# An earlier routing pass inside the last batches of a Mamba and MoE kernel

### Which function is being tuned?

```python
def step(h, inp):
    dA, dBu, c = inp
    h = dA * h + dBu
    y = jnp.einsum('bds,bs->bd', h, c)
    return (h, y)
...
y = ys.transpose(1, 0, 2) + x_conv * D
y = y * jax.nn.silu(z)
return y @ W_out.T
...
x = _layernorm(x + mamba(x))
logits = flat @ Wr
top_vals, top_idx = jax.lax.top_k(logits, TOP_K)
weights = jax.nn.softmax(top_vals, axis=-1)
top1 = top_idx[:, 0]
w_top1 = weights[:, 0]
h = jax.nn.gelu(jnp.einsum('td,edh->teh', flat, W1), approximate=False)
y = jnp.einsum('teh,ehd->ted', h, W2)
y_sel = jnp.take_along_axis(y, top1[:, None, None], axis=1)[:, 0, :]
x = _layernorm(x + w_top1[:, None] * y_sel)
```

### What was edited?

The turns and logits of the six groups come every one and a half slots instead of every two, two half-steps being looked at per slot; the logits of a group follow its turn by two half-steps, and ScalarE's copy stands two slots behind the slot of the turn instead of four. The choice of experts moves from slot 12 to slot 8 of the last batch, the output projection of the batch before from slots 12 and 13 to 10 and 11, the ranks from 14 to 11, its residual from 14 to 12, its statistics from 15 to 13 and its normalization from 15 to 14. The banks `CB` and `PJ` change places: the projection waits for the logits to be read out of `CB` and writes there, and the ranks write to `PJ`.

```diff
--- before.py
+++ after.py
@@ -71,16 +71,13 @@
 W2_IN = 2
 CLEAR_IN = 3
 
-TURN = 15
-TURN_EVERY = 2
-TURN_TO_LOGITS = 2
-TURN_TO_COPY = 4
-LAST_CHOOSE = 12
-LAST_RANK = 14
-LAST_OUT = 12
-LAST_RES = 14
-LAST_STAT = 15
-LAST_NORM = 15
+TURN = 30
+LAST_CHOOSE = 8
+LAST_RANK = 11
+LAST_OUT = 10
+LAST_RES = 12
+LAST_STAT = 13
+LAST_NORM = 14
 LAST_NORM_IN = 4
 ACT_NUMBERS = 3
 STAGE = 4
@@ -679,18 +676,17 @@
             make_ub(first, 0)
             pe.wait_ge(s_wl, 48)
 
-            def early_routing(at):
-
-                for g in range(EG):
-                    if at == TURN + TURN_EVERY * g + TURN_TO_LOGITS:
-                        if g == 0:
-                            pe.wait_ge(s_utc, NH * B)
-                        logits(g)
-                for g in range(EG):
-                    if at == TURN + TURN_EVERY * g:
-                        if g == 0:
-                            pe.wait_ge(s_utc, NH * (B - 1) + 1)
-                        turn_tokens(g, PJ)
+            def early_routing(step):
+
+                g, stage = divmod(step, 3)
+                if 0 <= g < EG and stage == 0:
+                    if g == 0:
+                        pe.wait_ge(s_utc, NH * (B - 1) + 1)
+                    turn_tokens(g, PJ)
+                if 0 <= g < EG and stage == 2:
+                    if g == 0:
+                        pe.wait_ge(s_utc, NH * B)
+                    logits(g)
 
             def slot(b, i, more):
 
@@ -754,18 +750,20 @@
                         wait(pe, s_oa, b.n)
                         turn_u(nb, 1, CB)
                     if b.before_last:
-                        early_routing(i)
+                        for h in range(2):
+                            early_routing(2 * i + h - TURN)
 
             def last_body(b):
                 for i in range(NU):
                     slot(b, i, False)
                     if i in (LAST_OUT, LAST_OUT + 1):
                         if i == LAST_OUT:
-                            pe.wait_ge(s_xTc, EG)
-                        out_proj(b.step(-1), PJ, [2 * (i - LAST_OUT), 2 * (i - LAST_OUT) + 1])
-                    early_routing(NU + i)
+                            pe.wait_ge(s_lgt, 1)
+                        out_proj(b.step(-1), CB, [2 * (i - LAST_OUT), 2 * (i - LAST_OUT) + 1])
+                    for h in range(2):
+                        early_routing(2 * (NU + i) + h - TURN)
                     if i == LAST_RANK:
-                        ranks(0, CB)
+                        ranks(0, PJ)
                 for i in range(NU - YLAG, NU):
                     y_sum(b, i)
                 pe.wait_ge(s_h, 2 * B * NU)
@@ -1042,7 +1040,7 @@
 
             def early_copies(unit):
                 for g in range(EG):
-                    if unit == TURN + TURN_EVERY * g + TURN_TO_COPY:
+                    if unit == (TURN + 3 * g) // 2 + 2:
                         copy_turned(g, PJ)
 
             def copy_turned(g, bank):
@@ -1324,7 +1322,7 @@
             def place_early():
 
                 n = PARTS[0][1] - PARTS[0][0]
-                count(0, CB)
+                count(0, PJ)
                 link(nc.vector.tensor_scalar(cnti[:, :], upto[0][:, :, n - 1], float(P - 1), None, ALU.add))
                 full_tiles()
                 link(nc.vector.tensor_copy(tiles[:, :], cnti[:, :]))
@@ -1385,7 +1383,7 @@
                     if i == NU - 1:
                         weigh(0)
                     if i == LAST_RES:
-                        add_residual(b.step(-1), PJ)
+                        add_residual(b.step(-1))
                     if i == LAST_STAT:
                         stats(b.step(-1))
                         mean_var(b.step(-1))
```

### What does the profiler show before the change?

One profiled execution on the slowest core, in us unless ns is written; L12 is line 12 of the kernel. 1 busy time (PEld: TensorE's weight loads), 2 busy tenths in 40 slices (PEclk: granted clock), 3 DMA queues, 4 the chain that ended last, 5 costly groups with the idle time before them and its releaser, 6 DMA issues.

```text
span 595.1 us, 12223 instructions
## 1 busy us (share of the span) xinstructions
PE 514.0 (86%) x4511; PEld 413.4 (69%) x4511; DVE 451.8 (76%) x712; ACT 391.4 (66%) x624; POOL 457.6 (77%) x312
## 2 busy tenths in 40 slices
PE   6888999999999999999999999798986301999990
PEld 3446787786778778777877777687976301999990
DVE  4769788988998898899889889996897250466661
ACT  4799598489758858884895888567522111777740
POOL 5257987888987949998798989988757774488884
PEclk9979999999999999999999999998997655999995
DMA  6622443425543984533243243334224112122210
GB/s 216 210 95 76 143 142 125 146 100 177 207 142 105 227 156 165 181 104 141 91 177 122 99 158 108 143 106 163 72 72 151 47 52 72 37 70 74 70 37 4
DMA packets 38203, 71.17 MB, mean 120 GB/s; under 512 B 13422, under 2 KB 24050, under 8 KB 35968
## 3 DMA queue, kind: packets, MB, share of 16 engines
q1 hardware_dynamic: 35872, 66.15, 34.8%
q0 software_dynamic: 2272, 4.24, 2.2%
HBM read 60.85 MB, written 9.97 MB: 119 GB/s over the span
## 4 chain that ended last, share of the span: by engine, by line
PE 48%; ACT 14%; DVE 13%; POOL 12%; issue 10%; DMA 1%; SPq 0%; POOLq 0%; DVEq 0%; ACTq 0%
PE UB L627 16%; PE Y L645 11%; DVE hs L1185 7%; POOL out_dram L1556 6%; ACT da L954 5%; PE PJ L557 4%; PE CB L557 4%; POOL sorted_tokens L1545 3%; PE CB L605 2%; PE PJ L566 2%; ACT ex L906 2%; ACT relu L908 2%; PE Y L640 1%; PE UB L655 1%; PE CB L790 1%
## 5 line engine op out<-in xcount | busy, mean ns | idle before, releaser
L1484 POOL TENSOR_TENSOR hc<-hs,csb 128x1024 f32<-128x1024 f32 x128 | 322.6, 2534 | 76.2 <-DVE hs L1185 51.0
L1185 DVE TENSOR_TENSOR_SCAN hs<-da,UB 128x512 f32<-128x512 f32 x256 | 293.5, 1201 | 47.7 <-PE UB L627 47.6
L954 ACT ACTIVATE da<-delta,A 128x512 f32<-128x512 f32 x256 | 172.4, 717 | 49.6 <-DVE hs L1185 49.5
L627 PE MATMUL UB<-diagb,uT 64*128 64x128 f32 x2048 | 155.1, 290 | 6.4 <-DVE hs L1185 6.4
L627 PEld LDWEIGHTS UB<-diagb,uT 64*128 64x128 f32 x2048 | 129.7, 188 | 29.9 <-issue 20.4
L645 PE MATMUL Y<-ident,hc 128*128 128x128 f32 x1024 | 136.5, 278 | 0.8 <-POOL hc L1484 0.8
L645 PEld LDWEIGHTS Y<-ident,hc 128*128 128x128 f32 x1024 | 117.4, 143 | 26.0 <-issue 18.0
L1410 DVE SCALAR_TENSOR_TENSOR hs<-Y,hs 128x128 f32<-128x128 f32 x39 | 13.7, 351 | 48.1 <-PE Y L835 40.6
L1556 POOL DMA_INDIRECT out_dram<-hs,num x39 | 40.4, 1036 | 11.1 <-issue 9.6
L919 ACT ACTIVATE sq<-ex,logp 128x1024 f32<-128x1024 f32 x32 | 36.5, 1148 | 12.5 <-DVE sq L1168 12.3
L826 PE MATMUL UB<-hs,da 128*128 128x128 f32 x312 | 43.0, 283 | 0.0
(11 more groups left out here) (191 smaller groups left out, 588.0 us busy)
## 6 DMA issues: line engine op xcount, KB each, us to landing
csb<-C_rows SPq DMA_DIRECT2D x64, 512.0 KB, 3.8
diagb<-B_diagonals SPq DMA_DIRECT2D x15, 1024.0 KB, 6.5
sorted_tokens<-zero SPq DMA_DIRECT2D x1, 2600.0 KB, 18.7
hs<-sorted_tokens SPq DMA_DIRECT2D x39, 65.0 KB, 1.9
B_diagonals<-sz SPq DMA_DIRECT2D x2, 1024.0 KB, 6.0
xtok<-in_x SPq DMA_DIRECT2D x8, 256.0 KB, 3.3
w_sb<-in_w SPq DMA_DIRECT2D x1, 2048.0 KB, 9.7
diagb<-in_w SPq DMA_DIRECT2D x1, 2048.0 KB, 8.0
```

The lines of the kernel that those rows point to most:

```text
L627: last = nc.tensor.matmul(token_rows(b.buffer(i), r, j), uT[rows, b.par, j, h, :], diagb[rows, g, j, :, at:at + 2], start=True, stop=True)
L954: nc.scalar.activation(da[:, i % NB4, a, :], delta[:, b.par, h, :], ACT.Exp, scale=A[:, h, 2 * p + a:2 * p + a + 1]).then_inc(s_a, 1)
L1185: nc.vector.tensor_tensor_scan(hs[:, i % NB4, a, :], da[:, i % NB4, a, :], UB[b.buffer(i)][:, :, :, a].rearrange("p j t -> p (j t)"), 0.0, ...
L1484: nc.gpsimd.tensor_tensor(hc[:, i % NB4, :, :], hs[:, i % NB4, :, :], csb[:, p % NCB, :, :], ALU.mult).then_inc(s_hc, 1)
```

### How fast was the old version?

| | before |
|---|---|
| median of 3 runs | 597.05 us |
| profiled execution, its own time | 597.05 us |
| its span | 595.1 us |
| TensorE, matmuls | 514.0 us (86%) |
| VectorE | 451.8 us (76%) |
| GpSimd | 457.6 us (77%) |
| ScalarE | 391.4 us (66%) |

### Did it help?

New time over old: 1.0089, so slower.

The changed kernel takes 602.26 us (median of 7 executions, 600.86 to 604.87), the kernel before 597.03 us (median of 7, 596.25 to 599.38): 5.2 us or 0.9% slower, ratio 1.0089, 95% interval 1.0059 to 1.0118. The profiled execution of the changed kernel took 604.94 us with a span of 603.1 us. The 18 executions on record lie in two groups: seven from 600.38 to 600.97 us, with a mean granted clock of 0.933 to 0.938, and eleven from 602.01 to 605.42 us, with 0.925 to 0.931; so a median of few executions can move by 1 or 2 us with the share of each group, and even the lower group is over 3 us slower than the kernel before.

The account below looks back on a forecast made before the run. Bound in the last batch's scan by VectorE's scans and TensorE making their input with two buffers. 3.7 + 0.4 - 1.5 + 1.6 - 1.7 = 2.5, about 2.8 us with less wait at the end: 594.2 us, range 591.2 to 597.8.

Parts of the forecast that it names:

- The old stall goes: Start of last batch: ScalarE's first copy no longer waits behind its tile numbers; scan begins about 3.7 us sooner.
- half-speed sums: Start of last batch: sums TensorE ran at a low clock before; some 0.4 us of them goes too.
- The packed turns and logits cost only their own time, about 1.5 us: Last batch ahead of slot 8: TensorE's extra logits (0.99 us) and turn (0.49 us) add about 1.5 us.
- pessimistic case: Slots 10 to 13: clock stays half after TensorE's slot 9 idling, early copies hold ScalarE back; 600 us.
- The price of a wait: Behind the choice of experts: TensorE idles some 5 us, output projection follows at low clock; 1.7 us of new waits.
- The choice of experts moved to slot 8: Last batch: same 5.3 us of VectorE work elsewhere; slots 9 to 11 lose about 1.6 us waits, 1.7 us new.
- The earlier residual, statistics and normalization only change places: Tail of the last batch: these three steps moved earlier, with no term of their own in the sum.
- What is won before the first store reaches the end whole: From the first row store at 457.24 us: 32 GpSimd stores and later stages follow, so earlier gains reach the end whole.

### Why was the prediction wrong?

The forecast was 594.2 us, 2.8 us faster, in a range of 591.2 to 597.8; the kernel took 602.26 us, 5.2 us slower. **The main cause is a new wait in the order of ScalarE's work, with the low TensorE clock that follows it.** With the faster pace the copy of the fourth turned group stands in unit 5 of the last batch, ahead of the copy that frees the `Y` bank in unit 6. It waits 1.66 us for a turn that TensorE makes only at the end of slot 3, so TensorE idles 2.38 us before the first sums of slot 4 and then works at 1.2 GHz, half its clock, in the profiled execution until 424 us (granted clock 0.50 to 0.54 from 410 to 422 us). With the two copies of `Y` put one unit earlier and nothing else changed, the kernel took 597.52 us: 4.7 of the 5.2 us. The forecast gain did not appear either: in that trace 1.8 us are won up to the middle of the last batch and 1.7 us lost again behind it, most of them to the normalization's new place.

Point by point:

- *The old stall goes.* Right. Before, ScalarE's first copy stood behind its tile numbers and TensorE waited 2.7 us for it; after, that wait is gone, and VectorE is busy 7.08 us between 402 and 410 us against 4.51. With the new wait removed too, the gate in slot 8 (VectorE's product with `sz`, in the middle of the last batch) started at 423.60 us against 425.42 before: 1.8 us won up to there, where 2.6 us had been put down (3.7 for the stall and 0.4 for its half-speed sums, less 1.5 for the packed work).
- *The packed turns and logits cost only their own time, about 1.5 us.* This is the step that failed. It counted the work that moved on TensorE and not what stands behind each copy in ScalarE's program. In the trace the copy ahead of the one out of `Y` waited 1.66 us, TensorE 2.38 us behind it, and the whole came to 4.7 us by the medians. The prediction named copies that "hold ScalarE back" only inside its pessimistic case, and worked nothing out for it. A stall of the same sort, a TensorE wait behind a ScalarE copy with a dip of the clock behind it, was in the trace before and had just been read as the gain.
- *The price of a wait.* The forecast put a slump of the clock only after the choice of experts, as 1.7 us. The one it missed cost as much as the wait that set it off by the medians, and more in the traces: with 20 transposes whose result nobody uses put into the wait, the wait stayed, the clock held at full speed, and the gate in slot 8 came 5.7 us sooner (426.03 against 431.73 us in the two traces); by the medians the kernel gained 2.3 us (600.0 us). Taking the wait out as well gained 2.4 us more in the trace and 2.5 us by the medians. The profiled execution had nearly 14 us of half clock; that others had less is likely but not shown.
- *The choice of experts moved to slot 8: loses 1.6 us of waits and gains 1.7.* Close. From the start of the gate to the first instruction behind the last scan it took 24.66 us before and 25.34 us after, and the latter holds the statistics too, 1.2 us that were behind it before. The long half clock behind the choice that the pessimistic case feared did not come: the granted clock was 0.88 and 0.69 from 438 to 446 us, then 1.00. The moved tail made neither the wait nor its half clock: with choice, projection, ranks, residual, statistics and normalization put back and only the pace left changed, the kernel still took 599.95 us against 597.22 us, with the same wait of 2.4 us. The tail does cost something on top, 2.3 us between the medians of 602.26 and 599.95 us; the parts do not add up, as both kernels' executions lie in two groups.
- *"The earlier residual, statistics and normalization only change places."* Wrong for the normalization. In slot 14 it stands ahead of GpSimd's last product and pushes it back by its own 1.9 us (457.31 to 459.17), onto VectorE's placing of the tokens; there a shift of 8 numbers took 2.35 us against 0.17 us. With the normalization back in slot 15 the shift took 0.17 us, the way from the last scan to the first store fell from 8.24 to 6.64 us, and the kernel took 600.61 us (the interval overlaps that of the changed kernel, so the traces carry this reading, not the times). From the gate in slot 8 to the first store it took 31.82 us before, 33.58 us in the changed kernel, 33.52 us with the copies of `Y` earlier, and 31.93 us with the normalization last as well: the moved tail lost 1.7 us, and 1.6 of them to this one place. What the Trainium skill states in "SBUF — State Buffer", section "Who interferes with whom", is that VectorE and GpSimd share a pair of ports under an exclusive lock, that `tensor_scalar` can enter the two-port modes that need it when its operands meet their conditions, and that whichever engine issues second is blocked for the whole instruction of the first. The trace agrees: the product ran from 459.13 for 2.34 us, and the shift, begun at 459.15, ended with it.
- *What is won before the first store reaches the end whole.* Right for this change, with the sign turned: the first store came 8.07 us later and the span was 8.0 us longer. It is not a rule: from the first store to the end the traces show 137.9 us before, 137.8 us after and 137.9 us with the copies earlier, but 138.5 us with both edits and 139.4 us with only the normalization put back.

With both edits made, the copies earlier and the normalization last, the kernel took 596.71 us against 596.95 us (ratio 0.9995, 0.9979 to 1.001). So even the mended change brings nothing that can be measured; in its one trace the first store comes 2.1 us earlier and the span is 1.5 us shorter, and why so little of that shows in the median stays open. Whether the kernel before would gain from the earlier copies of `Y` by themselves was not run.

### What carries over to other kernels?

When a producer and its copy are moved to earlier places in two in-order programs, list for every copy what stands behind it on its engine, and ask of each whether someone waits for it. Here two copies in the wrong order cost 4.7 us, more than the 2.8 us that the whole change was to win. A short wait on TensorE is to be priced with the slump of the clock behind it. In a stretch where VectorE does many small dependent steps, look at where GpSimd's large products fall: here one step of 0.17 us took 2.35 us beside such a product.

### What did the runs show of the hardware?

- A wait of TensorE of 2.4 to 2.7 us around the start of the last batch was followed by half clock (1.2 GHz) in each of the four traces that have one: before (2.7 us of wait, 3.4 us worth of half clock by the two windows of 402 to 410 us), after (13.7 us), the normalization in slot 15 (6.8 us, by windows of 0.62 and 0.53) and the tail as before (10.2 us, by windows of 0.61, 0.50 and 0.61), each worked out as the clock lost times 4 us times 2. Behind the wait the clock stayed low although TensorE's rows are busy 4.00 us of 4, and how long differed between the last three, which have the same program around the wait. The Trainium skill, "TensorE: Matmul & The Clock Gate", Part 1, says that the clock is gated by how busy the engine has lately been and that the monitor's window runs free of the kernel's start. That the length differs from trace to trace agrees with this; no run here shows the monitor itself.
- Transposes of the identity into free columns of a bank held the clock at 1.00 through the same wait: 20 of them, 2.35 us.
- The 18 executions of the changed kernel spread from 600.38 to 605.42 us. The seven up to 600.97 us have a mean granted clock of 0.936 and the eleven from 602.01 us on one of 0.929; 0.007 of 601 us is an estimated 4 us of clock lost, and the two groups' mean times lie 3.5 us apart. So the clock and the time go together. That the differing length of the half clock behind the new wait is what differs is likely, but only argued: each kernel has one trace, and the kernel before spreads too (596.28 to 599.89 us in 23 executions, with 0.944 to 0.929).
